# Node degrees counted inside the edge sort, an inverse root by Newton on VectorE, and second PSUM banks for layer 2's products, in a four-layer graph network

## The diff under test

Degrees are no longer counted in `load_tables`. In the sort, ScalarE makes for every tile and order the sign of (place of a node minus place of the edge), and one matmul with the window's one-hot adds it to a PSUM bank for each order (`ps_deg`); one small product with a difference matrix (`step_down`) behind the loop turns these sums into degrees. `ps_rank` falls from two banks an order to one: the product with `ones` goes, and TensorE waits for the read of the tile just before instead of the one before that. The edges that found no slot are part of these counts; only edges past the sort's columns are still added in `load_tables`, if there are any (before, one batch was always added). The power -0.5 becomes a chain of 18 instructions on VectorE (shift, one multiply-add, four Newton steps). In layer 2, `ps_y` and `ps_inp` take two banks each, as does `ps_sum` in the second pass, and ScalarE of the first pass copies `inp` ahead of the relu.

```diff
+def inverse_root(ch, dve, out, of, half, tmp):
+
+    ch(dve.tensor_scalar(tmp.bitcast(I32), of.bitcast(I32), 1, None, ALU.logical_shift_right))
+    ch(dve.tensor_scalar(out.bitcast(I32), tmp.bitcast(I32), -1.0, float(0x5F3759DF), ALU.mult, ALU.add))
+    ch(dve.tensor_scalar(half, of, -0.5, None, ALU.mult))
+    for _ in range(4):
+        ch(dve.tensor_tensor(tmp, out, out, ALU.mult))
+        ch(dve.tensor_tensor(tmp, tmp, half, ALU.mult))
+        ch(dve.scalar_tensor_tensor(out, tmp, 1.5, out, ALU.add, ALU.mult))
+    ch(dve.tensor_scalar(tmp, of, 0.0, BIG, ALU.is_equal, ALU.mult))
+    ch(dve.tensor_scalar(tmp, tmp, BIG, None, ALU.mult))
+    ch(dve.tensor_tensor(out, out, tmp, ALU.add))
...
+            dve.wait_ge(consts, 8)
+            ch(dve.tensor_tensor(t["step_down"][:, :], t["ident"][0:W, 0:W], t["step_down"][:, :], ALU.subtract))
+            ch(dve.tensor_tensor(t["step_down"][:, 0:1], t["step_down"][:, 0:1], t["ident"][0:W, W - 1:W], ALU.add))
+            ch(dve.tensor_scalar(t["step_down"][:, :], t["step_down"][:, :], 0.5, None, ALU.mult))
...
+            ch(dve.tensor_scalar(t["past_place"][:, :, :], t["win"][:, :, :], -1.0, 0.5, ALU.mult, ALU.add))
...
-    ps_rank = [[ctx.enter_context(nc.psum_tensor(f"ps_rank{k}_{b}", [P, 512], FP32)) for b in range(2)] for k in range(2)]
+    ps_rank = [ctx.enter_context(nc.psum_tensor(f"ps_rank{k}", [P, 512], FP32)) for k in range(2)]
+    ps_deg = [ctx.enter_context(nc.psum_tensor(f"ps_deg{k}", [W, 512], FP32)) for k in range(2)]
...
+            def places(i, c):
+                tile = i.count(c, 1)
+                wait(act, used, tile - M + 1)
+                for k in range(2):
+                    act.activation(past[:, c % M, k, :], t["iota_w"][:, :], ACT.Sign, bias=t["past_place"][:, k, bass.ds(tile, 1)]).then_inc(to_place, 1)
...
+            rounds(act, [(0, self_windows), (0, places), (10, carry_on)], 0, NT, QUEUE)
...
+                wait(dve, used, tile - M + 2)
...
-                    dve.tensor_tensor_reduce(junk[:, k, :], hotw[:, c % M, k, :], ps_rank[k][c % 2][:, 0:NW], 1.0, 0.0, ALU.mult,
+                    dve.tensor_tensor_reduce(junk[:, k, :], hotw[:, c % M, k, :], ps_rank[k][:, 0:NW], 1.0, 0.0, ALU.mult,
...
-            dve.tensor_scalar(differ[:, :], ps_node[:, 0:NW], 0.5, None, ALU.mult).then_inc(node_sb, 1)
-            dve.tensor_scalar(late_f[:, :], ps_late[0][0:1, 16:18], float(P * z.nt), None, ALU.min).then_inc(node_sb, 1)
-            dve.wait_ge(node_sb, 2)
-            dve.tensor_tensor(t["n_self"][:, 1:NW], differ[:, 1:NW], differ[:, 0:NW - 1], ALU.subtract)
-            dve.tensor_tensor(t["n_self"][:, 0:1], differ[:, 0:1], differ[:, NW - 1:NW], ALU.add)
-            dve.tensor_copy(t["n_late"][:, 0:2], late_f[:, :])
-            dve.tensor_tensor(t["n_late"][:, 2:3], late_f[:, 0:1], late_f[:, 1:2], ALU.max).then_inc(node_sb, 1)
+            dve.tensor_scalar(differ[:, 2, :], ps_node[:, 0:NW], 0.5, None, ALU.mult).then_inc(node_sb, 1)
+            dve.tensor_scalar(late_f[:, :], ps_late[0][0:1, 16:19], float(P * z.nt), None, ALU.min).then_inc(node_sb, 1)
+            for k in range(2):
+                dve.tensor_copy(differ[:, k, :], ps_deg[k][:, 0:NW]).then_inc(node_sb, 1)
+            dve.wait_ge(node_sb, 4)
+            dve.tensor_tensor(t["n_self"][:, 1:NW], differ[:, 2, 1:NW], differ[:, 2, 0:NW - 1], ALU.subtract).then_inc(node_sb, 1)
+            dve.tensor_tensor(t["n_self"][:, 0:1], differ[:, 2, 0:1], differ[:, 2, NW - 1:NW], ALU.add).then_inc(node_sb, 1)
+            dve.tensor_copy(t["n_late"][:, :], late_f[:, :])
+            dve.wait_ge(differed, 1)
+            dve.wait_ge(node_sb, 6)
+            for k in range(2):
+                dve.tensor_tensor(t["degree"][:, k, :], t["n_self"][:, :], ps_rank[k][0:W, 0:NW], ALU.add)
...
-                for b in range(2):
-                    pe.matmul(ps_rank[k][b][:, 0:NW], zeros[:, 0:P], zeros[:, 0:NW], start=True, stop=True)
+                pe.matmul(ps_rank[k][:, 0:NW], zeros[:, 0:P], zeros[:, 0:NW], start=True, stop=True)
+                pe.matmul(ps_deg[k][:, 0:NW], zeros[:, 0:W], zeros[:, 0:NW], start=True, stop=False)
             pe.matmul(ps_node[:, 0:NW], zeros[:, 0:W], zeros[:, 0:NW], start=True, stop=False)
...
+                    add = lambda part, at: pe.matmul(ps_rank[k][:, 0:NW], part[:, :], hotw[:, at % M, k, :], start=False, stop=True,
                                                      skip_group_check=True)
-                    wait(pe, taken, (tile - 2) * 2 + k + 1)
-                    if not isinstance(tile, int) or tile >= 2:
-                        add(t["after"], c - 2)
+                    wait(pe, taken, (tile - 1) * 2 + k + 1)
                     if not isinstance(tile, int) or tile >= 1:
-                        add(t["ones"], c - 1)
+                        add(t["after"], c - 1)
                     pe.wait_ge(hot, tile * 2 + k + 1)
                     add(t["before"], c).then_inc(rank, 1)
+                pe.wait_ge(to_place, tile * 2 + 2)
+                for k in range(2):
+                    ins = pe.matmul(ps_deg[k][:, 0:NW], past[:, c % M, k, :], hotw[:, c % M, k, :], start=False, stop=False)
+                ins.then_inc(used, 1)
...
-            pe.matmul(ps_late[0][:, 16:18], t["ones32"][:, :], t["many"][:, :], start=False, stop=True).then_inc(counted, 1)
+            pe.matmul(ps_late[0][:, 16:18], t["ones32"][:, :], t["many"][:, :], start=False, stop=True)
+            for k in range(2):
+                pe.matmul(ps_deg[k][:, 0:NW], zeros[:, 0:W], zeros[:, 0:NW], start=False, stop=True)
+            pe.matmul(ps_late[0][:, 18:19], t["ones32"][:, :], t["many"][:, 0:1], start=True, stop=True).then_inc(counted, 1)
+            pe.wait_ge(node_sb, 4)
+            for k in range(2):
+                ins = pe.matmul(ps_rank[k][0:W, 0:NW], t["step_down"][:, :], differ[:, k, :], start=True, stop=True)
+            ins.then_inc(differed, 1)
...
-    assert z.ng % 4 == 0
     tab = sb("tab", [P, 2, NW, 2], I32)
     own_end = sb("own_end", [P, NW])
-    hot_d = sb("hot_d", [P, 4, 2, G, W], BF16)
...
-    n_dir = [sb("n_in", [W, NW]), sb("n_out", [W, NW])]
-    ps_deg = [[ps(f"deg{k}{half}") for half in range(2)] for k in range(2)]
+    beyond, root, part = sb("beyond", [W, NW]), sb("root", [W, NW]), sb("part", [W, NW])
+    n_dir = [t["degree"][:, k, :] for k in range(2)]
...
+    FIRST = z.cols // LATE
     with nc.Block() as block:
-        def listed(eng, tile):
-            tile(0)
+        def behind(eng, tile):
+
             total = eng.value_load(t["n_late"][0:1, 2:3], min_val=0, max_val=P * z.nt)
-            with eng.If(total > P * LATE):
-                with eng.Fori(1, z.batches) as i:
-                    tile(i)
+            with eng.If(total > 0):
+                tile(FIRST, 0)
+                with eng.Fori(FIRST + 1, z.batches) as i:
+                    tile(i, i - FIRST)
 
...
-            pool.iota(t["rs_out"][:, :].rearrange("p (g w) -> p g w", w=G), [[GN, z.ng], [1, G]], base=0, channel_multiplier=G,
+            pool.iota(beyond[:, :].rearrange("p (g w) -> p g w", w=G), [[GN, z.ng], [1, G]], base=0, channel_multiplier=G,
                       allow_small_or_imprecise_dtypes=True).then_inc(ids, 1)
-            wait_then_step(pool, based, 1, step)
-            pool.tensor_tensor(t["rs_out"][:, :], t["rs_out"][:, :], t["pow"][0:W, 0:1].to_broadcast([W, NW]), ALU.pow).then_inc(ids, 1)
...
+            def add_late(i, n):
+                links = [0]
...
+                    dve.tensor_tensor(n_dir[k], n_dir[k], ps_late[k][0:W, 0:NW], ALU.add).then_inc(added, 1)
+                dve.wait_ge(added, n * 2 + 2)
+            behind(dve, add_late)
+            last = Chain(dve, fin)
+            for k in range(2):
+                last(dve.tensor_scalar(inv[k][:, :], n_dir[k], 1.0, None, ALU.max))
+                last(dve.reciprocal(inv[k][:, :], inv[k][:, :]))
+            last(dve.tensor_scalar(t["n_self1"][:, :], t["n_self"][:, :], 1.0, None, ALU.add))
+            dve.wait_ge(ids, 1)
+            last(dve.tensor_scalar(beyond[:, :], beyond[:, :], float(z.n), None, ALU.is_ge))
+            last(dve.tensor_tensor(beyond[:, :], beyond[:, :], n_dir[1], ALU.add))
+            inverse_root(last, dve, t["rs_out"][:, :], beyond[:, :], root[:, :], part[:, :])
...
-
-            def one_hot(i, c):
-                g = fix(i, c, LONG)
-                wait(dve, counted, g - 4 + 1)
-                shape = [P, G, W]
-                for k in range(2):
-                    ins = dve.tensor_tensor(hot_d[:, c % 4, k, :, :], t["slot_place"][:, k, bass.ds(g * G, G)].unsqueeze(2).to_broadcast(shape),
-                                            t["iota_w"][:, :].unsqueeze(1).to_broadcast(shape), ALU.is_equal)
-                ins.then_inc(hot, 1)
-
-            def degrees(i, c):
-                if c % 4 != 3:
-                    return
-                g, half = fix(i, c, LONG), (c // 4) % 2
```

(124 more changed lines are left out.)

## What the kernel has to compute

```python
# layer 0
agg = segment_sum(h[src], dst)
deg = segment_sum(ones, src)
norm = (deg ** (-0.5))[:, None]
x = layernorm(x + relu(agg @ kernel * norm + bias))
# layer 1 divides by in_deg and out_deg (at least 1); layer 2 (twice):
def sage(h):
    agg = segment_sum(h[src], dst) / maximum(cnt, 1.0)[:, None]
    return agg @ lw.T + lb + h @ rw.T
x = layernorm(x + relu(sage_n(relu(sage_f(x))) + x @ fc_w.T + fc_b))
# layer 3: graph attention with 4 heads, then layernorm
```

## The kernel as it stood

| | before |
|---|---|
| median of 3 runs | 6621.22 us (6616.4 to 6621.51) |
| profiled execution, its own time | 6614.46 us |
| span of the profile | 6612.5 us |
| PE busy | 5394.7 us (82%) |
| DVE busy | 5116.6 us (77%) |
| ACT busy | 3409.7 us (52%) |
| POOL busy | 4411.1 us (67%) |
| mean DMA rate | 183 GB/s |

### One profiled run, no edit

The page is one execution under the profiler, slowest core; times in us unless marked ns, Lnnn a source line. Parts: engine busy times, 40 slices in busy tenths (PEclk is TensorE's granted clock), DMA queues, the critical chain, the costliest instruction groups (busy, mean ns, idle before and its releaser), DMA issues. The chain is left out here.

```text
span 6612.5 us, 143427 instructions
## 1 busy us (share of the span) xinstructions
PE 5394.7 (82%) x34299; PEld 4027.0 (61%) x34299; DVE 5116.6 (77%) x19011; ACT 3409.7 (52%) x9480; POOL 4411.1 (67%) x4091
## 2 busy tenths in 40 slices
PE   3777777246999958888888688868999899999996
PEld 1333333244666636666666488867888677777774
DVE  9988888366999948888888634437888698888995
ACT  2444333004666637777777523325666455555553
POOL 2777777537888758888888477757777555555552
PEclk9999999557999979999999899989999899999997
DMA  5400000005998869999999589979999666555662
GB/s 203 143 2 2 2 2 2 6 1 166 273 271 272 260 179 241 240 239 240 240 242 239 144 252 260 260 206 299 326 323 324 187 177 168 159 164 162 167 174 85
DMA packets 701909, 1207.06 MB, mean 183 GB/s; under 512 B 126358, under 2 KB 359158, under 8 KB 701584
## 3 DMA queue, kind: packets, MB, share of 16 engines
q1 hardware_dynamic: 564080, 934.51, 48.2%
q0 software_dynamic: 137504, 269.36, 16.3%
HBM read 784.62 MB, written 418.94 MB: 182 GB/s over the span
## 5 line engine op out<-in xcount | busy, mean ns | idle before, releaser
L972 POOL TENSOR_TENSOR l_rstd<-l_rstd,pow 112x4 f32<-112x4 f32 x336 | 413.5, 1231 | 552.6 <-DVE l_rstd L967 547.8
L983 ACT ACTIVATE l_new<-l_res,l_shift,l_rstd 112x128 f32<-112x128 f32 x1344 | 552.9, 487 | 257.4 <-DVE l_shift L977 254.3
L1006 POOL DMA_INDIRECT l_rows_in<-heads_rows,l_idx_in x448 | 554.6, 1238 | 132.1 <-issue 125.5
L571 POOL DMA_INDIRECT edges_dst<-carry_r,idx x448 | 441.9, 986 | 245.2 <-issue 243.7
L432 ACT ACTIVATE to_win<-iota_win,past_win 128x448 bf16<-128x448 f16 x784 | 460.9, 656 | 267.4 <-PE ps_node L533 204.4
L472 DVE CUSTOM_DVE_ANT_0 junk<-hotw,ps_rank 128x448 f32<-128x448 bf16 x896 | 520.2, 612 | 101.1 <-PE ps_rank L535 70.0
L1006 POOL DMA_INDIRECT l_rows_in<-in_x,l_idx_in x448 | 495.5, 1106 | 130.2 <-issue 124.1
L1006 POOL DMA_INDIRECT l_rows_out<-other_rows,l_idx_out x448 | 489.1, 1092 | 136.5 <-issue 124.7
L1006 POOL DMA_INDIRECT l2a_rows_in<-x_rows,l2a_idx_in x448 | 429.9, 960 | 180.5 <-issue 161.6
L1006 POOL DMA_INDIRECT l_rows_in<-own_rows,l_idx_in x448 | 458.2, 1023 | 129.4 <-issue 116.3
L1006 POOL DMA_INDIRECT l2b_rows_in<-h_rows,l2b_idx_in x448 | 451.2, 1007 | 132.9 <-issue 127.5
(11 more groups left out here) (453 smaller groups left out, 17225.6 us busy)
## 6 DMA issues: line engine op xcount, KB each, us to landing
state_rows<-l_state SPq DMA_DIRECT2D x112, 469.0 KB, 4.5
heads_rows<-l2b_heads SPq DMA_DIRECT2D x112, 455.0 KB
l_late<-late_dst SPq DMA_DIRECT2D x224, 224.0 KB
x_rows<-l_new SPq DMA_DIRECT2D x224, 224.0 KB
own_rows<-l_tab SPq DMA_DIRECT2D x112, 448.0 KB
other_rows<-l_tab SPq DMA_DIRECT2D x112, 448.0 KB
l_other<-other_rows SPq DMA_DIRECT2D x112, 448.0 KB
l_own<-own_rows SPq DMA_DIRECT2D x112, 448.0 KB
```

The source lines that it names most:

```text
L571: pool.indirect_dma_start(dram["edges"][k], bass.IndirectOffsetOnAxis(ap=idx[:, r, k:k + 1], axis=0), carry[:, r, k, :], None, bounds_chec ...
L972: pool.tensor_tensor(self.rstd[:, b, :], self.rstd[:, b, :], self.t["pow"][0:W, 0:G], ALU.pow).then_inc(self.rstd_ready, 1)
L983: ins = act.activation(out[:, w, :], r[:, w, :], ACT.Identity, scale=self.rstd[:, b, w:w + 1], bias=self.shift[:, b, w:w + 1])
L1006: pool.indirect_dma_start(self.rows[:, r, w, :], None, self.table, bass.IndirectOffsetOnAxis(ap=self.idx[:, r, w:w + 1], axis=0)).then_inc ...
```

## Forecast, written ahead of the run

The prediction took one engine at a time to bound the table stage, GpSimd's sends the sort, and a copy wait and DMA layer 2's passes. Sum: 6621 - 201 + 4 = 6424 us, range 6405 to 6446.

## Timing with the edit

The kernel now needs 3.2% less time.

The changed kernel takes 6405.97 us (median of four runs, 6396.03 to 6408.7), against 6618.81 us before, also the median of four runs: a ratio of 0.9679, 95% interval 0.9662 to 0.9696, or 212.8 us less. The spans of the two profiles differ by 207.6 us. PE is busy for 5367.1 us, DVE for 4992.1, ACT for 3670.5 (260.8 more) and POOL for 4343.0 (68.1 less).

The account below looks back on a forecast made before the run.

Parts of the forecast that it names:

- What sets the end of the table stage: Table stage: VectorE's degree count, then GpSimd's 71.8 us power, lie on the path; ending near 1309 instead of 1510 saves 201 us.
- The sort as a free place for the count: Sort: GpSimd's sends, 1150 us, pace it; VectorE's one-hots fill the single bank's gap, so 3 us (0 to 10) added.
- The strongest other way out: Sort: single bank stretches a tile from 2.57 to over 3.05 us, giving back over 201 us, about 6640 us; slower 0.02.
- Layer 2's banks: Layer 2, both passes: banks don't touch the first pass's 0.7 us copy wait; second has full DMA share; 0 us.
- the sort's and loading's term: Sort and loading stage: 3 us for the single rank bank's alternation and 1 us for loading's new instructions.

## Afterwards

### Why the prediction was right, and where its sizes were off

The forecast was 6424 us with a range of 6405 to 6446; 6406 us were measured, at the range's lower end.

**What sets the end of the table stage.** The prediction held that in this stage one engine at a time is the path: VectorE counting degrees, then GpSimd alone with the power, 71.8 us in the trace. This is the main cause of the gain, and it is shown. From the first list load to the next stage's first load the stage took 230.2 us before and 28.8 after, 201.4 less, where 201 were forecast. Its pieces came as sized: 10.7 us for the 18 instructions of the inverse root (10 forecast), 8.3 for reciprocals, clamps and the additions (8), 3.9 for the lists (4), 4.4 for the store (4). These forecasts make 26 us and were taken as 28; 27.3 were measured, and 1.5 ahead of the first of them. With the power alone put back on GpSimd the stage took 82.8 us: so 54.0 of the 201.4 us are the power's, net of the chain that replaces it and of the list copies and the store, which ran beside the power there. The other 147.4 are the move of the count into the sort. By the trace of the kernel before, 132.4 of them are the count itself and 8.3 the edges without a slot; the rest is the start of the stage, which no longer waits for the lists to land and be copied. The count was not put back alone.

The Trainium skill, GPSIMD Engine Reference, section Engine selection, sends elementwise additions, products and maxima on a tile to VectorE and calls GpSimd about 2 times slower for operations of two inputs. The trace agrees on the direction; for a power, which is another operation, the distance was larger, 71.8 us against 10.7 us for a chain of 18.

**The sort as a free place for the count.** The prediction put 3 us on the new order of work there, since GpSimd's sends pace the sort. The start of the table stage moved by 1.5 us, with 261 us more work on ScalarE in all. GpSimd's pace is shown by leaving half of its sends out: in the kernel before, the last send then started at 1156.7 us instead of 1269.5, and the last rank was read at 1144.0 instead of 1184.4. The margin was mis-sized, though: the loop under the sends ran at 2.35 us a tile, where VectorE's busy time makes 2.17, and the two sends of a tile take 2.56. VectorE's reads of ranks waited 0.17 us a tile there, 42.2 us in all for TensorE and 33.2 us for nothing that the profile shows. The strongest other way out, that a single bank of ranks stretches a tile beyond the sends, did not come: without half of the sends (one run of each kernel) the changed loop was 26 us shorter than the old one, and VectorE waited 5.2 us for ranks instead of 42.2. Why it is shorter was not separated: the product with `ones`, the bank and the waits changed together.

**Layer 2's banks.** The prediction counted nothing for them, because the first pass waits for a copy that the banks don't touch and the second moves 322 GB/s at a full DMA share. That held in the kernel before, where no wait of TensorE in layer 2 ends at a read of these banks: alone they gave a ratio of 1.0004 (0.9995 to 1.0013). In the changed kernel the 74.9 us of waiting for the copy stayed at 74.9, and without the banks it took 6415.2 us, with an interval that overlaps the whole change's.

**The 18 us between forecast and result.** The sum was 201 less and 4 back. 2.5 us of the gap are the sort's and loading's term (1.5 for 4), 2.4 the reference time, which was 6618.8 in the later runs and not 6621.2. The rest lies in stages that the sum left at zero: layer 1 was 4.6 us shorter, layer 3 11.2 us, the second pass of layer 2 10.2 us longer, and the medians differ by 5 us more than the profiles. The prediction took unchanged code for unchanged time. The experiment with the power back on GpSimd showed that this holds only to some tens of us: layer 3 took 1360.9 us there and 1336.5 us once VectorE ran 18 instructions ahead of it whose result nothing reads, with 22.2 us of the difference in nine stops of VectorE at one line. Which property of the program moves layers 1 and 3 between the kernel before and the changed one was not settled.

### What to carry to other kernels

In a stage where one engine at a time works, every instruction counts in full, so such a stage is the first place to empty; and the place to put its work is a loop that another engine paces, here the sends of GpSimd. A second buffer is worth a try where the trace shows a wait that ends at the first one: here no wait did in layer 2, and the second banks gave nothing that could be measured. When one part of a change is undone to price it, price it in its own stage: with the power put back on GpSimd, the table stage took 54.0 us more and the whole kernel 86, of which 32 lay in a layer that the edit did not touch.

### What the runs showed of the hardware

A power of 112x448 elements took GpSimd 71.8 us in one instruction, while VectorE's reciprocal of the same size took 2.95 us and each step of its chain 0.39 or 0.63 us.

In layer 3 VectorE stood nine times at one line, up to 5.7 us at a time, for nothing that the profile shows; its loop there makes ten passes, so nine jumps back (24 of the 112 groups run ahead of the loop, 8 in each pass, 8 behind it). The line is the first instruction of VectorE in a pass. With the power put back on GpSimd the second instruction of a pass stood nine times as well, 2.2 to 3.2 us at a time, and 18 instructions more in front of the layer took that away. In the changed sort VectorE stood ten times, 4.3 to 4.8 us at a time, at its read of ranks, the first instruction of a loop of eleven passes, and the sends hid it. The Trainium skill, Runtime: NRT & Kernel Launch, section Instruction fetch mechanics, states that a taken branch to a target outside the two pages that an engine holds waits for a fetch. The count of the stops and their place agree with this; that they are fetches is not shown by a row of these runs.
